# Slot attention with a mixture of experts on one core: groups written out, gelu kept in PSUM, context columns by transposing transfers

**Profile.** How to read it: one execution, slowest core, us unless ns; L and a number is a source line. 1 busy time by engine, 2 the same in 40 slices (tenths; PEclk the granted TensorE clock), 3 DMA queues, 4 the chain that set the end, 5 groups by cost and what they waited for, 6 DMA issues and landing times.

```text
span 857.9 us, 31055 instructions
## 1 busy us (share of the span) xinstructions
PE 662.3 (77%) x12876; PEld 571.3 (67%) x12876; DVE 685.1 (80%) x1406; ACT 526.1 (61%) x1048; POOL 529.2 (62%) x446
## 2 busy tenths in 40 slices
PE   2656899958676499985767569998676859998697
PEld 1545899845555499984556569997364659998476
DVE  5786899977986499996979559998697869999476
ACT  3664566648676256664858436666576755666375
POOL 5973787884574177878465237888565717787300
PEclk9767799988998599998989869999698989999799
DMA  8754000001310400000221130000031100000000
GB/s 176 182 146 134 3 4 3 4 12 42 102 41 2 122 3 4 3 4 11 74 72 38 38 85 4 3 5 3 12 108 37 38 12 3 5 3 3 2 2 12
DMA packets 15456, 33.45 MB, mean 39 GB/s; under 512 B 1411, under 2 KB 10259, under 8 KB 15307
## 3 DMA queue, kind: packets, MB, share of 16 engines
q1 hardware_dynamic: 15307, 31.36, 14.0%
HBM read 30.29 MB, written 0.92 MB: 36 GB/s over the span
## 4 chain that ended last, share of the span: by engine, by line
issue 31%; PE 25%; POOL 20%; DVE 18%; ACT 4%; DMA 2%; SPq 1%; POOLq 0%; ACTq 0%; DVEq 0%
POOL ctx_raw L755 8%; POOL ctx_rstd L753 7%; PE score_ps L418 5%; PE upd_ps L431 5%; DVE soft L1016 4%; DVE score_ps L992 3%; PE upd_ps L436 3%; PE score_ps L478 3%; PE score_ps L465 2%; DVE top L985 2%; PE gru_ps L399 2%; PE gru_ps L400 2%; DVE qk L890 1%; POOL attn L807 1%; DMA soft<-in_L_ffn_w_dram 1%
## 5 line engine op out<-in xcount | busy, mean ns | idle before, releaser
L807 POOL TENSOR_TENSOR attn<-soft,attn 125x672 f16<-125x672 f32 x96 | 140.6, 1464 | 29.5 <-ACT attn L674 28.6
L478 PEld LDWEIGHTS score_ps<-w_t,hidden 128*128 128x128 f16 x1536 | 103.6, 104 | 59.4 <-DVE hidden L1052 37.3
L813 POOL TENSOR_TENSOR soft<-soft,rden 125x672 f32<-125x672 f32 x96 | 126.0, 1312 | 24.3 <-DVE rden L1010 24.3
L478 PE MATMUL score_ps<-w_t,hidden 128*128 128x128 f16 x1536 | 116.8, 231 | 28.9 <-DVE hidden L1052 28.9
L1052 DVE TENSOR_TENSOR hidden<-hid,hidden 128x448 f16<-128x448 f32 x128 | 99.4, 785 | 48.2 <-ACT hidden L702 47.6
L418 PE MATMUL score_ps<-qk,ctx_cols 128*128 128x56 f16 x3456 | 113.5, 192 | 10.5 <-DVE qk L890 5.6
L755 POOL TENSOR_TENSOR ctx_raw<-ctx_raw,ctx_rstd 125x1536 f32<-125x1536 f32 x32 | 116.9, 3652 | 2.5
L418 PEld LDWEIGHTS score_ps<-qk,ctx_cols 128*128 128x128 f16 x3456 | 106.4, 99 | 12.6 <-issue 9.8
L985 DVE TENSOR_REDUCE top<-score_ps 125x12 f32<-125x672 f32 x96 | 81.9, 853 | 38.7 <-PE score_ps L418 33.6
L431 PE MATMUL upd_ps<-attn,ctx_rows 126*128 126x56 f16 x3456 | 108.1, 189 | 3.3 <-POOL attn L807 3.0
L465 PE MATMUL score_ps<-ycols,w_t 128*128 128x448 f16 x384 | 105.4, 393 | 5.1 <-ACT hid L707 5.1
(11 more groups left out here) (127 smaller groups left out, 1220.1 us busy)
## 6 DMA issues: line engine op xcount, KB each, us to landing
ctx_raw<-in_ctx_dram SPq DMA_DIRECT2D x32, 672.0 KB
soft<-in_L_ffn_w_dram SPq DMA_DIRECT2D x16, 256.0 KB, 5.0
ctx_raw<-in_ctx_dram SPq DMA_DIRECT2D x32, 78.0 KB
x_in<-in_x_dram SPq DMA_DIRECT2D x4, 224.0 KB, 2.7
out_dram<-acc SPq DMA_DIRECT2D x4, 224.0 KB, 3.2
soft<-in_L_xattn_gru_wih_dram SPq DMA_DIRECT2D x1, 192.0 KB, 3.6
soft<-in_L_xattn_gru_whh_dram SPq DMA_DIRECT2D x1, 192.0 KB, 3.8
ctx_rows<-hidden SPq DMA_DIRECT2D x1, 144.0 KB
```

The source lines that it names most:

```text
L478: mm = pe.matmul(score_ps[:, 2 + e % 2, t * D:(t + 1) * D], hidden[:, n % HRING, hp, t * ROWS:t * ROWS + D], w2_t[:, wp, e, c * D:(c + 1) ...
L807: nc.gpsimd.tensor_tensor(attn[0:TP, s % 3, LO], soft[0:TP, s % 4], attn[0:TP, s % 3, HI], ALU.subtract).then_inc(attn_ready, 1)
L813: nc.gpsimd.tensor_tensor(a, a, rden[0:TP, s % 2].unsqueeze(2).to_broadcast([TP, CHUNKS, SLOTS]), ALU.mult).then_inc(soft_ready, 1)
```

**Starting point.**

| | us |
|---|---|
| median of three runs (862.13 to 865.19) | 862.6 |
| the profiled execution | 859.8 |
| its span, first instruction to last | 857.9 |
| PE busy (77% of the span) | 662.3 |
| DVE busy (80%) | 685.1 |
| ACT busy (61%) | 526.1 |
| POOL busy (62%) | 529.2 |

**Reference program.**

```python
Pn = rmsnorm(P, input_norm_w)                    # P is ctx_1024: (32, 1500, 128)
k_proj, v_proj = Pn @ Wk.T, Pn @ Wv.T
for _ in range(3):
    q_proj = rmsnorm(slots, slot_norm_w) @ Wq.T
    scores = einsum('bkd,bmd->bkm', q_proj, k_proj) * SCALE
    attn = softmax(scores, axis=-2)              # over the slots
    attn = attn / (attn.sum(-1, keepdims=True) + EPS)
    updates = einsum('bkm,bmd->bkd', attn, v_proj)
    slots = gru_cell(updates, slots, ...)
x = x + slots                                    # slots began as layernorm(x)
y = layernorm(x)
probs = softmax(y @ router_w.T); top 2 of 8
for eid in range(8):                             # hidden width 512
    out += w[:, None] * (gelu(y @ w1[eid].T) @ w2[eid].T)
x = x + out
```

**Patch.**

1. **Groups written out.** The loops over groups 0 to 2 become plain Python loops on all five engines, so that every group is written out with constants, as group 3 was.
2. **Gelu in place.** `hid32` goes. Gelu is written back into the PSUM bank that it reads; the cast to the high part and the subtraction of the low part read that bank. The banks are a ring of four, two of `score_ps` and two of `upd_ps` (`up_home`), and `up(n)` waits for the subtraction of step n - 4 where it waited for the gelu of step n - 2.
3. **Context columns by transfers.** For groups 1 to 3, SP issues one transposing DMA per batch from `ctx_rows` to `ctx_cols` (`turn_ctx`, 786 KB each, 24 in all), after `rows_ready` of that batch and behind the load of batch b + 3. PE's transposes and the copies of DVE and ACT go, 24 matmuls and three copies a batch. The scores of batch b wait for `cols_turned[b]`. The context of group 0 is still transposed by PE.
4. **Steps at new places.** `square_ctx(i+1, e+2)` at c = 3 (one step earlier for the same batch), `sum_squares` at c = 0 (one earlier), `rows_hi` at c = 2 (one later), the last `rows_lo` one later; the row statistics at step 7, POOL's `rstd_rows` after the scaling of batch 2, the normalisation still at step 15, `turn_normed` one step earlier.

```diff
+        def up_home(n):
+            return (score_ps if n % 4 < 2 else upd_ps)[:, n % 2, 0:PW]
...
+            def turn_ctx(j, b):
+                wait(sp, rows_ready, nth(j, PAIR, b + 1))
+                sp.dma_start(ctx_cols[:, b].rearrange("p h c d -> p (h c) d"),
+                             ctx_rows[:, b].rearrange("p h c d -> p (h c d)"), transpose=True)\
+                    .then_inc(cols_turned[b], DMA)
...
-                    for b in range(RAW, PAIR):
-                        load_ctx_next(i, b)
+                    for b in range(PAIR):
+                        if b + RAW < PAIR:
+                            load_ctx(i + 1, b + RAW)
+                        turn_ctx(i + 1, b)
...
-            with sp.Fori(0, NPAIR - 1) as i:
-                body(i, True)
-            body(NPAIR - 1, False)
+            for i in range(NPAIR):
+                body(i, i < NPAIR - 1)
...
+                        wait(pe, cols_turned[b], nth(i - 1, DMA, DMA))
...
-                wait_reuse(pe, gelu_ready, i, CH, n - 1)
+                wait_reuse(pe, hid_ready, i, CH, n - 3)
...
-                    if more and n >= CH:
-                        turn_ctx(i + 1, PAIR - 1, n - CH)
-                    e, c = divmod(n, HC)
-                    if more and e >= 1 and c >= 1 and n < CH:
-                        turn_ctx(i + 1, e - 1, c - 1)
...
-                    nc.scalar.copy(hidden[:, n % HRING, HI, 0:PW], hid32[:, n % GRING, :]).then_inc(hid_hi_ready, 1)
+                    nc.scalar.copy(hidden[:, n % HRING, HI, 0:PW], up_home(n)).then_inc(hid_hi_ready, 1)
...
-                        if c == 0 and EARLY <= e + 1 < PAIR:
-                            square_ctx(i + 1, e + 1)
-                        if c == 1:
+                        if c == 3 and EARLY <= e + 2 < PAIR:
+                            square_ctx(i + 1, e + 2)
+                        if c == 2:
                             rows_hi(i + 1, e)
...
-                        if EARLY <= e + 1 < PAIR and c == 1:
+                        if EARLY <= e + 1 < PAIR and c == 0:
                             sum_squares(i + 1, e + 1)
-                        if 1 <= e and c == 1:
-                            copy_turned(i + 1, e - 1)
-                        if n == 3 * HC + 3:
+                        if n == HC + 3:
                             wait(dve, x_loaded, nth(i + 1, DMA, DMA))
                             row_stats(x_in)
+                        if n == 3 * HC + 3:
                             normalize(x_in, nth(i + 1, LNT_PER, RT))
```

More of the change, by code:

```diff
@@ L38 @@
 DOWN_LAG = CTILES
-GRING = 3
 HRING = 4
@@ L152, in slot_attention_moe @@
         rows_hi_ready, rows_ready, ctx_turned = sem("rows_hi_ready"), sem("rows_ready"), sem("ctx_turned")
+        cols_turned = [sem(f"cols_turned{b}") for b in range(PAIR)]
         cols_by_dve, cols_by_act = sem("cols_by_dve"), sem("cols_by_act")
@@ L282, in load_ctx @@
                 r = b % RAW
-                src = ctx[batch_of(j, b):batch_of(j, b) + 1] if isinstance(j, int) else ctx[bass.ds(batch_of(j, b), 1)]
-                src = src.rearrange("o (p c) d -> p (o c) d", c=CHUNKS)
+                src = ctx[batch_of(j, b):batch_of(j, b) + 1].rearrange("o (p c) d -> p (o c) d", c=CHUNKS)
                 if b >= RAW:
                     wait(sp, rows_ready, nth(j, PAIR, b - RAW + 1))
-                elif not (isinstance(j, int) and j == 0):
+                elif j > 0:
                     wait(sp, rows_ready, nth(j, PAIR, b + RAW * (raw_uses(b) - 1) + 1 - PAIR))
@@ L560, in body @@
                         down(i, n - DOWN_LAG)
-                    if more and n >= CH:
-                        turn_ctx(i + 1, PAIR - 1, n - CH)
-                    e, c = divmod(n, HC)
-                    if more and e >= 1 and c >= 1 and n < CH:
-                        turn_ctx(i + 1, e - 1, c - 1)
-                    if more and n == 4 * HC + 3:
+                    if more and n == 4 * HC + 2:
                         turn_normed(nth(i + 1, LNT_PER, RT))
@@ L574, in body @@
                     wait(pe, mixed, nth(i, EXPERTS, EXPERTS))
-            with pe.Fori(0, NPAIR - 1) as i:
-                body(i, True)
-            body(NPAIR - 1, False)
+            for i in range(NPAIR):
+                body(i, i < NPAIR - 1)
         EXP_TANH = "exp_and_others"
@@ L824, in body @@
                             rstd_h(i + 1, 0)
-                        if e == 3:
+                        if e == 2:
                             rstd_rows(nth(i + 1, LNT_PER, RT))
-            with pool.Fori(0, NPAIR - 1) as i:
-                body(i, True)
-            body(NPAIR - 1, False)
+            for i in range(NPAIR):
+                body(i, i < NPAIR - 1)
         @block.vector
@@ L1081, in body @@
                             qk_lo(i + 1, 0)
-            with dve.Fori(0, NPAIR - 1) as i:
-                body(i, True)
-            body(NPAIR - 1, False)
+            for i in range(NPAIR):
+                body(i, i < NPAIR - 1)
 _INS = ['x', 'ctx_1024', 'L0_xattn_Wq', 'L0_xattn_Wk', 'L0_xattn_Wv', 'L0_xattn_gru_wih', 'L0_xattn_gru_whh',
```

27 lines of the change are left out of this document (11 added, 16 removed).

**Outcome.** The kernel now needs 7.6% less time.

| | us |
|---|---|
| before, median of 4 runs (862.13 to 869.9) | 863.9 |
| changed kernel, median of 4 runs (797.23 to 800.31) | 799.3 |
| ratio, with its 95% interval | 0.924 [0.919, 0.929] |
| profiled execution of the changed kernel, its span | 797.2, 795.4 |

The forecast was 800, in a range of 774 to 842. Between the two profiled executions the span falls by 62.5 us (857.9 to 795.4).

A forecast was written before the change was run, and what follows sets the result against it. The prediction saw a ring of waits among DVE, POOL and ACT in the FFN stage. From 859.8 it took 47 us for FFN stages and 15 for written-out groups, added 2.8 for the median: 800 us, range 774 to 842.

The forecast's parts named there:

- Groups written out: Returns of the group loop: writing groups out saves 15 us in all, with bounds of 8 and 18.
- The stage: FFN stage of groups 0 to 2: 67.2 us instead of 83.0, saving 47 us in three groups.
- The clash: FFN periods: POOL's scaling and DVE's `rows_lo` come due together; the second waits 0.8 to 2.4 us, giving 7.5 to 9.1.
- The period of 8.3: FFN stage, four steps from one accumulation to the next: 8.3 us taken, where 9.66 was profiled.
- the prediction's sign: FFN stage: accumulations 7.5 to 9 us apart would show the forecast right.
- by transfers: DMA queue in each FFN period: 5 us for a transpose plus 3.3 for a load make 8.3 us.
- The rivals of slow transfers: FFN stage limited by transposing transfers: mildly, 830 to 852 us (chance 0.12); loads starved, 896 us at T = 13 (0.12).
- DVE alone: FFN stage: DVE's own work sets the period, stage 60.8 us, total 781 down to 774; chance 0.11.
- Gelu in PSUM: FFN subtraction into `hidden` reads PSUM: about 0.63 us against 0.618, and neither waits for POOL nor holds it up.
- Transposes off PE: FFN preparation: PE had room; per batch PE loses 24 matmuls, DVE one copy, ACT two; a transfer takes 5 us.
- Squares that wait 0 to 1 us for loads: ACT's squares of the context: waits of 0 to 1 us for loads would show the forecast right.
- The case's bounds: The forecast's main case: a period of 7.5 to 9.1 us, total 782 to 822 us; chance 0.56.

The follow-up runs named there:

- early casts: The changed kernel with `rows_hi` and `rows_lo` both at c = 1: 777.9 us, ratio 0.899; with gelu also back in SBUF, 814.1 us.
- dead transposes: Changed kernel with gelu in SBUF, plus 24 uncopied PE transposes a batch: 810.1 us on a batch ready long before, 823.3 us on the batch just cast.
- four slots: The changed kernel with four slots of `ctx_raw` instead of three, so loads go out a batch earlier: 789.1 us.

**Why the prediction was right, and where its steps were not.**

*The stage.* 67.2 was forecast, 67.0 to 67.7 came; three groups give 47.4 us where 47 were summed. The clash was placed rightly, at both of its ends (DVE second: 9.3 us, and 10.6 with the normalisation; POOL second: less). The period of 8.3 is right as a mean: the four after the statistics are 34.5 us together in group 0, where 33.2 and 1.1 for the normalisation were summed. The single periods are 6.5 to 10.6 us, where the prediction's sign said 7.5 to 9, so that the mean came out to 0.1 us is partly luck.

*The reason for 8.3.* This step failed: the term "by transfers". The prediction found 7.5 to 9.1 from the clash and 8.3 from "by transfers 5 + 3.3", and took the second. Three kernels contradict it: loads that can't be late leave the stage as it is, early casts bring 6.6 with the same transfers, and twice the transposes give 10.6 where 2 x 5 + 3.3 would be 13.3. What set the periods was the clash, which the early casts remove. The prices were off too. No row shows the 3.3 us of a load; its share of the queue's time gives 2.9. The queue's share gives 4.7 us a transpose (29.4% of 795.4, less 14.0% of 857.9, over 24), near the 5 that was taken, but by throughput it is some 3.85: packet times overlap, as the DMA share of 1.09 from 229.35 to 235.3 in the changed kernel shows. The Trainium skill's page "DMA: Bandwidth & Descriptors", section Latency and other measured facts, gives 261 GB/s for a transpose with a non-contiguous middle dimension; 786 KB in 3.85 us are 204 GB/s, between the page's figure and the one taken.

*The rivals of slow transfers.* Their formula, 47.2 us plus four times T, let every one of four loads pay in full. The first pays less (late by 2.7 us, the others by 3.9 to 4.3): three slots give some slack, and the queue has to fill first. With twice 3.85 the formula gives 78 where the kernel with doubled transposes has 73.2, but that kernel has the early casts too, so the T at which the change would turn slower stays open.

*DVE alone* was put at 0.11 and is what one more move of two instructions brings: 60.8 us a stage was worked out, 59.9 to 61.0 were measured with the early casts.

*Gelu in PSUM.* The prices held: 0.617 to 0.622 us against 0.618, so the 65 ns that the Trainium skill's page "Perfetto Trace Analysis", section Optimizing Scalar/DVE Operations, would add for PSUM are not to be seen on this instruction. That the subtraction no longer excludes POOL held as well. What it is worth was not priced by itself, and could not be: 12.3 us beside the late casts, 36.2 beside the early ones.

*Transposes off PE.* "PE had room" is shown: dead transposes cost nothing that the runs could tell. What the step left out is the wait: PE's transposes stood in its queue for `rows_lo` with up steps behind them. SP carries that wait now, and behind it stand only loads that need a later `rows_lo` themselves, and the store. That was 13.3 us, good to some 7 us by the two intervals.

*Groups written out.* 15 was taken. The spans show 13.1 in the three transitions (8.4 + 5.8 - 1.1) and 1.7 in the first attention stage (from its first round to its 24th it takes 89.6 where it took 91.3); alone it is worth 16.7 by the medians. PE's 4.0 us of idleness for nothing at the return are gone: in the changed kernel it goes on 0.29 us after the accumulation. In the loop-free kernel without the other parts two FFN stages are 2.7 us longer than before (85.6 and 85.5). There the scaling starts first and a subtraction waits for it (210.60 and 210.79, 3.05 us), in periods of 10.4 us; in group 1 `rows_lo` starts first and the scaling takes 4.79 us (413.25 and 413.36), in periods of 9.7. What decides who comes first stays open.

*Squares that wait 0 to 1 us for loads.* They waited up to 2.9 in the stages. With four slots they don't, and the stage is as long.

*The case's bounds.* Periods of 7.5 to 9.1 and a loop worth 8 to 18 us make some 788 to 817, not the 782 to 822 that the forecast's case was given; the measured time lies in both.

**What to carry to other kernels.**

Two limits that come out alike (a clash at 7.5 to 9.1 and a rate at 8.3) are told apart by moving one of them, not by adding them into one number; and a transfer rate limits a stage only after its queue has eaten the slack that the buffers give. Look in every in-order queue at what stands behind a wait: taking a wait on another engine's late result off PE was worth some 13 us, while the work beside it was free. The worth of one part depends on the others (early casts: 21 us with gelu in PSUM, none with it in SBUF), so undo parts one by one from both ends before calling one of them useless.

**What the runs showed of the hardware.**

- A transposing transfer of 786 KB holds the issuing queue of SP 3.6 to 5.8 us (median 5.2), where an issue of a plain load takes 0.33 and 0.40 (medians of its two parts); its packets have some 250 bytes (74,496 more packets for 24 transfers), and it lands 5.5 to 9.2 us after its issue.
- POOL's scaling and a DVE instruction with both inputs in SBUF take turns, whichever comes second waiting for the other's end (3.17 us for a 0.62 us subtraction, 4.2 for a 2.75 us scaling behind `rows_lo`); with one input in PSUM neither is delayed (at most 0.626 us for 128 subtractions, and at most 2.756 for the scalings of the kernel with early casts).
- Behind the wait of 4.05 us PE runs at the lower of its two levels, 1.2 GHz (granted clock 0.51 from 229.35 to 235.3), and an up step's three matmuls show 1.32 us instead of 0.73; from 235.7 on the granted clock is 1.00 and they show 0.73 again. The granted clock of a whole stage (0.85 to 0.93) made at most some 1 us of its length here.
